# An attention and feed-forward block: VectorE's lows and divisions in pieces, the last pair's sums as columns, an output product behind the token products

## The chip, the cores and the metric

The kernel runs on the 8 cores of one Trainium2 chip. Each core computes one element of the batch of 8, with no traffic between cores. The metric is the device time in microseconds of the slowest core; several executions give a median. A profile shows one execution.

## What is computed

Per core, x has 1024 tokens of 256 features. The reference, cut to what matters:

```python
mod = (silu(c) @ wmod).reshape(6, 1, 256); sa, ca, ga, sb, cb, gb = mod   # ga, gb kept away from 0
h = layernorm(x) * (1 + ca) + sa
# attention on h: its own layernorm, down projections to 128, 16 heads of 64, rope on q and k
attn = softmax(q @ k.T / 8)                  # 1024 x 1024 for each head
x = x + ga * (concat(attn @ v) @ w_out.T + h)
h = layernorm(x) * (1 + cb) + sb
# feed-forward: weights plus scaled outer products of 16 tokens (tokens 1 to 16 of h)
m1 = even[:4] x odd[:4];  m2 = even[4:] x odd[4:]
y = gelu(h @ (W1 + scale * m1).T + b1) @ (W2 + scale * m2).T + b2
x = x + gb * y
```

## The kernel before

The 16 heads are taken as NP = 8 pairs, one head on partitions 0 to 63, the other on 64 to 127. The queries and keys are split into a high part (rounded) and a low part (the rest), so that three fast products make a precise one. Each of the 8 pair steps has two kinds of score product. The maxima products (line 458) give scores of high parts with queries on the partitions; VectorE reduces them (line 1053), and a transposition and a small DMA put the negative maxima into `mrows`. The scores proper (lines 620, 625) have keys on the partitions; `mrows` is added by a fourth product; ScalarE takes the exponential into `Pt` (line 806). The value products (line 655) accumulate `Pt` into `O`. The softmax sums are not made there: GpSimd adds the `Pt` tiles up in `acc` (line 927, 14 additions per pair), and `sum_rows` (line 473) multiplies `acc` by ones, which gives the sums on all partitions of a head.

The division comes a step later. For pairs 0 to 5 ScalarE copies the sums out, SyncE (`finish`) lays them out over the partitions as `cs` by DMA, VectorE takes 16 reciprocals per partition (`invert`, line 1061), SyncE writes them to DRAM and reads them back broadcast as `rb`, and VectorE multiplies `VS` by `rb` (`normalise`, line 1066). For pairs 6 and 7 `own_sums` does without DMA: VectorE takes the reciprocals of the rows (line 1078) and multiplies (line 1085), a quarter of the tokens at a time.

A step is 8 batches of 4 slots. Slots 0 and 1 of a batch are each one key tile's scores for both heads, slot 3 the value products of the two tiles of the batch before. All other work has a place: `STEP` is a list of (slot, what, number) that gives TensorE's extra work at each slot, and at once the whole order of VectorE's work in the step. MAX2 are the last six maxima of this pair, ROPE and LOW make the next pair's rotated keys and queries and their low parts (`low`, line 1046, kind 0 is k, 1 is q), MAX1 are the first ten maxima of the next pair, at slots 15 to 31. VectorE works in that order and TensorE in its own; products for VectorE go round three M banks, so TensorE can be ahead of VectorE by three banks, of which one maxima unit takes two. Scores go round four T banks. `Pt` holds eight tiles.

The last step has its own list, `LAST`, and then `TAIL`: sums of pairs 6 and 7, the output projection in quarters of 256 tokens (`out`, line 483, 32 matmul instructions, 64 rows for two quarters), layer norm (`norm`, whose inverse root is GpSimd's, placed among its additions by `ROOT_AT`), transposition (`turn`, line 493), the token diagonals `D_sb` (`spread`, line 1109), their broadcast by TensorE (`lora`, line 501), with which VectorE updates and splits W1 and W2 (`add_lora`), and the two feed-forward products (`ffn1`, `ffn2`, line 508). `low_of_h3` (line 1145) makes the low part of the turned tokens. A float32 product is two matmul instructions.

Of the kernel before, what the change touches and what calls it, by code (L numbers as in the profile page):

```python
# [19 lines left out]
H, DH = 16, 64  # L20
R = 128
HID = 1024
P = 128
NP = H // 2
NT = S // P
# [18 lines left out]
PV = 2 * NT  # L44

# [38 lines left out]
ROOT_AT = (14,)  # L84
# [16 lines left out]
def taken_by_act(what, p):  # L101

    return what in ("turn", "v", "rows1", "rows2") or what == "sum" and p < NP - 1


def m_unit(p, what, n):

    pair = {"max1": p + 1, "rows1": p + 1, "sum": p - 1}.get(what, p)
    return ({"max1": "max", "max2": "max", "rows1": "rows", "rows2": "rows", "own_sum": "sum"}.get(what, what), pair, n)
# [6 lines left out]
TAIL = [("sum", 1), ("norm", 1), ("ffn1", 0), ("out", 2), ("norm", 2), ("turn", 1), ("lora", 2), ("lora", 3), ("out", 3),  # L116
        ("turn", 2), ("norm", 3), ("ffn1", 1), ("ffn2", 0), ("ffn1", 2), ("turn", 3), ("ffn2", 1), ("ffn1", 3),
        ("ffn2", 2), ("ffn2", 3), ("ffn2", 4)]


def m_order():
# [12 lines left out]
    return units + [(what, NP - 1, n) for what, n in TAIL if what not in ("norm", "turn", "ffn1")]  # L134
# [37 lines left out]
def build(nc, x, w_pair, w_swap, w_v, w_down, w_out, w1, w2, ln_cols, b1_cols, b2, lora_scale,  # L172
# [7 lines left out]
    with ctx:  # L180
# [44 lines left out]
        mx = sb("mx", [P, NHALF, NT])  # L225
        sodd = sb("sodd", [P, KD, 2 * LORA])
# [72 lines left out]
        own_inv, x1_done = sem("own_inv"), sem("x1_done")  # L299
# [7 lines left out]
        def _(sp):  # L307
# [33 lines left out]

            for p in range(NP):
# [12 lines left out]
                if p == NP - 1:  # L355
# [15 lines left out]
        def _(pe):  # L371
# [95 lines left out]
            def sum_rows(p, half):  # L467

                bank, ready = (t_bank, t_ready) if p < NP - 2 else (m_bank, m_ready)
                bank = bank("sum", p, half)  # L470
# [869 lines left out]
```

## Time and profile before

| | us |
|---|---|
| median of 3 runs | 550.63 |
| lowest and highest | 547.31, 550.68 |
| the profiled execution | 546.28 |
| its span on the slowest core (core 1) | 544.7 |
| spans of the eight cores | 537.2 to 544.7 |
| TensorE busy | 499.6 (92%) |
| VectorE busy | 367.9 (68%) |
| GpSimd busy | 315.9 (58%) |
| ScalarE busy | 230.3 (42%) |

Times in the profile are microseconds from the span's start. PE is TensorE (PEld its weight loads), DVE VectorE, ACT ScalarE, POOL GpSimd, SP SyncE. L458 is line 458 of the kernel. The granted clock is TensorE's, as a share of its full 2.4 GHz. An idle time in brackets names what ended it.

### The profile page before, as it was taken

The numbers are of one execution on the slowest core, as the hardware profiler recorded it, in microseconds if no ns is written. First come the engines' busy times: TensorE is split into PE (matmuls) and PEld (weight loads), VectorE is DVE, ScalarE is ACT, GpSimd is POOL, SyncE is SP. The second block draws the span as 40 slices with busy tenths as digits, with TensorE's granted clock in tenths as the row PEclk, the third lists the DMA queues.
The fourth block names the chain that finished last, engine by engine and source line by source line (L and its number), as shares of the span: only waits on it lengthen the run. The fifth ranks groups of instructions, "written<-read, shape, count | busy, mean of one in ns | idle before, by whom it ended". The sixth has DMA issues, their size and how long they took to land.

```text
span 544.7 us, 7598 instructions; the slowest of 8 cores (537.2 to 544.7 us)
## 1 busy us (share of the span) xinstructions
PE 499.6 (92%) x2792; PEld 300.3 (55%) x2792; DVE 367.9 (68%) x601; ACT 230.3 (42%) x452; POOL 315.9 (58%) x157
## 2 busy tenths in 40 slices
PE   5889899999799979997998999799979999599997
PEld 4646555555445535553544455445535457188997
DVE  3788695667756756765667567856757774698742
ACT  1355436435345434353344345345425431153560
POOL 2269177967865785786669656965776980300000
PEclk8999999999899989997999799989979999799999
DMA  8400300010201020020002010101010500000001
GB/s 241 132 0 1 97 2 0 2 40 2 51 0 40 1 49 27 14 50 0 39 2 51 0 40 2 39 1 41 2 39 2 231 1 1 1 2 0 20 20 40
DMA packets 11588, 18.03 MB, mean 33 GB/s; under 512 B 4896, under 2 KB 8480, under 8 KB 11040
## 3 DMA queue, kind: packets, MB, share of 16 engines
q1 hardware_dynamic: 10608, 15.90, 9.5%
q10 hardware_dynamic: 944, 1.64, 1.0%
q8 instruction: 23, 0.38, 0.3%
q14 instruction: 13, 0.11, 0.1%
HBM read 12.13 MB, written 1.10 MB: 24 GB/s over the span
## 4 chain that ended last, share of the span: by engine, by line
PE 65%; DVE 16%; DMA 11%; issue 3%; ACT 2%; ACTq 1%; SPq 1%; POOL 1%; DVEq 0%
PE O L655 16%; PE T L620 10%; PE M L414 9%; PE M L458 5%; PE M L483 5%; DVE mxp L1053 5%; DMA rb<-inverse_sums 5%; PE T L508 4%; PE M L508 4%; PE T L625 4%; DVE q_low L1046 3%; DVE VS L1066 3%; DMA mrows<-top 2%; PE T L473 2%; PE T L441 2%
## 5 line engine op out<-in xcount | busy, mean ns | idle before, releaser
L927 POOL TENSOR_TENSOR acc<-acc,Pt 128x1024 f32<-128x1024 f32 x96 | 232.6, 2423 | 102.3 <-ACT Pt L806 93.4
L1053 DVE TENSOR_REDUCE mxp<-M 128x1 f32<-128x512 f32 x256 | 160.6, 681 | 105.3 <-PE M L458 105.0
L806 ACT ACTIVATE Pt<-T 128x512 f32<-128x512 f32 x256 | 136.7, 599 | 186.9 <-PE T L625 185.6
L655 PE MATMUL O<-Pt,Vp 128*64 128x512 f32 x512 | 133.5, 645 | 0.0
L458 PE MATMUL M<-k_high,q_high 64*128 64x512 f32 x256 | 69.7, 457 | 20.4 <-DVE mxp L1053 20.3
L458 PEld LDWEIGHTS M<-k_high,q_high 64*128 64x128 f32 x256 | 32.3, 187 | 78.1 <-DVE mxp L1053 41.5
L655 PEld LDWEIGHTS O<-Pt,Vp 128*64 128x64 f32 x512 | 34.2, 144 | 66.2 <-issue 51.4
L620 PE MATMUL T<-q_high,k_high 64*128 64x512 f32 x256 | 58.8, 415 | 0.0
L625 PE MATMUL T<-mrows,spread 64*128 64x512 f32 x256 | 56.7, 403 | 2.1 <-DMA mrows<-top 1.8
L620 PE MATMUL T<-q_high,k_low 64*128 64x512 f32 x256 | 55.9, 397 | 0.0
L620 PE MATMUL T<-q_low,k_high 64*128 64x512 f32 x256 | 55.9, 397 | 0.0
L927 POOL TENSOR_TENSOR acc<-Pt 128x1024 f32<-128x1024 f32 x16 | 38.9, 2434 | 20.2 <-ACT Pt L806 20.0
L858 POOL TENSOR_TENSOR rstd<-ve,neg_half 128x4 f32<-128x4 f32 (+1 forms) x8 | 7.8, 972 | 61.6 <-DVE ve L959 61.6
L625 PEld LDWEIGHTS T<-mrows,spread 64*128 64x128 f32 x256 | 29.1, 189 | 9.7 <-DMA mrows<-top 5.6
L620 PEld LDWEIGHTS T<-q_high,k_high 64*128 64x128 f32 x256 | 26.0, 191 | 12.2 <-issue 9.3
L620 PEld LDWEIGHTS T<-q_high,k_low 64*128 64x128 f32 x256 | 29.0, 189 | 4.7
L620 PEld LDWEIGHTS T<-q_low,k_high 64*128 64x128 f32 x256 | 29.0, 189 | 4.1
L483 PE MATMUL M<-wo,VS 128*128 128x256 f32 x128 | 28.2, 380 | 0.8 <-DVE VS L1085 0.8
L483 PEld LDWEIGHTS M<-wo,VS 128*128 128x128 f32 x128 | 24.2, 190 | 4.9 <-issue 1.7
L1066 DVE TENSOR_TENSOR VS<-VS,rb 128x1024 f32<-128x1024 f32 x6 | 14.4, 2407 | 13.0 <-DMA rb<-inverse_sums 13.0
L731 ACT ACTIVATE VS<-O 128x512 f32<-128x512 f32 x16 | 9.6, 598 | 27.1 <-PE O L655 27.1
L1040 DVE TENSOR_TENSOR rot<-M,swapped 128x512 f32<-128x512 f32 x28 | 19.4, 691 | 1.0
(169 smaller groups left out, 734.1 us busy)
## 6 DMA issues: line engine op xcount, KB each, us to landing
Vp<-VS SPq DMA_DIRECT2D x8, 512.0 KB, 3.0
rb<-inverse_sums SPq DMA_DIRECT2D x12, 256.0 KB, 4.2
w_sb<-in_w SPq DMA_DIRECT2D x2, 1024.0 KB, 9.2
xt<-in_x SPq DMA_DIRECT2D x2, 512.0 KB, 5.9
VS<-in_w_mod ACTq DMA_DIRECT2D x1, 1024.0 KB, 13.8
wp<-in_w_pair SPq DMA_DIRECT2D x8, 128.0 KB, 4.0
cos_sin<-in_rope SPq DMA_DIRECT2D x1, 1024.0 KB, 14.0
wo<-in_w_out SPq DMA_DIRECT2D x1, 1024.0 KB, 6.1
```

The source lines that it names most:

```text
L414: mm = pe.matmul(bank[:, :], weights(w, kind), (c_h, c_l)[m][:, kind, cols], start=(i == 0), stop=(i == len(PASSES) - 1))
L458: pe.matmul(bank[:, :], q_high[p % 2][head(h), t * P:(t + 1) * P], k_high[p % 2][head(h), half * HALF:(half + 1) * HALF], start=True, stop ...
L483: mm = pe.matmul(bank[:, t * D:(t + 1) * D], VS[:, f, (TPQ * q + t) * P:(TPQ * q + t + 1) * P], wo[:, f, :], start=(f == 0), stop=(f == NP ...
L508: mm = pe.matmul(bank[:, cols], of(weights[w], k), of(moving[m], k), start=(k == 0 and i == 0), stop=(k == n - 1 and i == len(PASSES) - 1))
L620: pe.matmul(banks[h][:, :], keys[head(h), kk], queries[head(h), q], start=(n == 0), stop=False)
L625: pe.matmul(banks[h][:, :], spread[head(h), :], mrows[head(h), q], start=False, stop=True)\
L655: mm = pe.matmul(OB[DH * h:DH * h + DH, :], Vp[u][:, k, DH * h:DH * h + DH], Pt[:, (2 * i + h) % P_RING, :], start=(k == 0), stop=(k == NT ...
L806: act.activation(Pt[:, j % P_RING, :], bank[:, :], ACT.Exp, scale=SCALE).then_inc(t_used, 1)
L927: pool.tensor_tensor(sl, Pt[:, before:before + 2, :] if k == 1 else sl, Pt[:, j % P_RING:j % P_RING + 2, :], ALU.add).then_inc(add_done, 1)
L1040: dve.tensor_tensor(rot[:, kind, cols], bank[:, :], swapped[:, kind, cols], ALU.add).then_inc(m_used, 1)
L1053: dve.tensor_reduce(mxp[:, part, at, m % 2:m % 2 + 1], filled("max", p, n, h)[:, :], AX.X, ALU.max)\
L1066: dve.tensor_tensor(VS[:, p, :], VS[:, p, :], rb[:, :], ALU.mult).then_inc(norm_done, 1)
```

## The change

In a pair step VectorE's order is new: `invert` comes first, ahead of the lows; each low is made in two halves of 512 columns, with a maxima unit between one and the next; the division is two halves, one behind the sixth and one behind the eighth MAX1. Pair 6 is now summed and divided as the pairs before it. Pair 7's sums become columns: `column_sums` multiplies tiles of `acc` by one column of ones, VectorE takes 8 reciprocals per partition, and `inverse_rows` spreads them as rows into a PSUM bank, by which VectorE multiplies `VS`. In `LAST` and `TAIL` the first output quarter moves from slot 26 to 23, the second from slot 26 to behind the first two token products, these to behind the second column sums, and the low part of the first turned tokens behind the token additions. GpSimd's root of the first quarter goes from before tile 14 to before tile 12. The loads of W1 and W2 move from the last step to the beginning. The diff, cut to its core (the lists that drive the engines follow from it):

```diff
+NORMED = 2 * (NP - 1)
...
 LOW, INVERT, NORMALISE = ([(None, what, n) for n in range(count)]
-                          for what, count in (("low", 2), ("invert", 1), ("normalise", 1)))
+                          for what, count in (("low", 4), ("invert", 1), ("normalise", 2)))
...
 STEP = MAX2[:2] + ROPE[:1] + SUM[:1] + MAX2[2:4] + ROPE[1:2] + SUM[1:] + MAX2[4:] + ROPE[2:3] + ROWS2 + ROPE[3:] + \
-       LOW[:1] + MAX1[:1] + LOW[1:] + INVERT + MAX1[1:5] + NORMALISE + MAX1[5:8] + MAX1[8:9] + ROWS1 + MAX1[9:]
+       INVERT + LOW[:1] + MAX1[:1] + LOW[1:2] + MAX1[1:2] + LOW[2:3] + MAX1[2:3] + LOW[3:] + MAX1[3:6] + \
+       NORMALISE[:1] + MAX1[6:8] + NORMALISE[1:] + MAX1[8:9] + ROWS1 + MAX1[9:]
...
-LAST = [(slot, "max2", n) for n, slot in enumerate((0, 1, 3, 4, 5, 7), EARLY)] + \
-       [(10, "rows2", 1), (10, "sum", 0), (14, "sum", 1), (22, "own_sum", 0), (26, "out", 0), (None, "norm", 0),
-        (26, "out", 1), (30, "turn", 0), (None, "spread", 0), (31, "lora", 0), (31, "lora", 1)]
+OWN_LAST = [(slot, "max2", n) for n, slot in enumerate((0, 1, 3, 4, 5, 7), EARLY)]
+LAST = OWN_LAST[:2] + SUM[:1] + OWN_LAST[2:5] + SUM[1:] + OWN_LAST[5:] + \
+       [(10, "rows2", 1), (None, "invert", 0), (None, "normalise", 0), (None, "normalise", 1), (19, "column", 0),
+        (22, "inverse", 0), (23, "out", 0), (None, "norm", 0), (30, "turn", 0), (None, "spread", 0)]
...
-ROOT_AT = (14,)
+ROOT_AT = (12,)
...
-    return what in ("turn", "v", "rows1", "rows2") or what == "sum" and p < NP - 1
+    return what in ("turn", "v", "rows1", "rows2") or what == "sum"
...
-TAIL = [("sum", 1), ("norm", 1), ("ffn1", 0), ("out", 2), ("norm", 2), ("turn", 1), ("lora", 2), ("lora", 3), ("out", 3),
-        ("turn", 2), ("norm", 3), ("ffn1", 1), ("ffn2", 0), ("ffn1", 2), ("turn", 3), ("ffn2", 1), ("ffn1", 3),
-        ("ffn2", 2), ("ffn2", 3), ("ffn2", 4)]
+TAIL = [("column", 1), ("lora", 0), ("lora", 1), ("h3_low", 0), ("out", 1), ("norm", 1), ("inverse", 1), ("ffn1", 0),
+        ("turn", 1), ("lora", 2), ("lora", 3), ("out", 2), ("norm", 2), ("ffn1", 1), ("turn", 2), ("ffn2", 0), ("out", 3),
+        ("norm", 3), ("ffn1", 2), ("turn", 3), ("ffn2", 1), ("ffn1", 3), ("ffn2", 2), ("ffn2", 3), ("ffn2", 4)]
...
+            sp.wait_ge(base_done, 2)
+            sp.dma_start(w1_sb[:, :, :], w1).then_inc(w12_in, 16)
+            sp.dma_start(w2_sb[:, :, :], w2).then_inc(w12_in, 16)
...
                     sp.wait_ge(pv_done, PV * p + 1)
                     sp.dma_start(wo[:, :, :], w_out).then_inc(wo_in, 16)
-                    sp.dma_start(w1_sb[:, :, :], w1).then_inc(w12_in, 16)
-                    sp.dma_start(w2_sb[:, :, :], w2).then_inc(w12_in, 16)
-                if 0 < p < NP - 1:
+                if p > 0:
                     finish(p - 1)
...
                 pe.wait_ge(add_done, ADDS * p + (half + 1) * ADDS // 2)
                 for h in range(2):
                     mm = pe.matmul(bank[DH * h:DH * h + DH, :], ones[:, 0:DH],
                                    acc[:, p % 2, h, half * HALF:(half + 1) * HALF], start=True, stop=True)
-                mm.then_inc(ready, 1)
+                mm.then_inc(t_ready, 1)
+
+            def column_sums(half):
+
+                bank = m_bank("column", NP - 1, half)
+                pe.wait_ge(add_done, ADDS * (NP - 1) + (half + 1) * ADDS // 2)
+                for h in range(2):
+                    for a in range(TPH):
+                        mm = pe.matmul(bank[:, TPH * h + a:TPH * h + a + 1],
+                                       acc[:, (NP - 1) % 2, h, half * HALF + a * P:half * HALF + (a + 1) * P],
+                                       ones[:, 0:1], start=True, stop=True)
+                mm.then_inc(m_ready, 1)
+
+            def inverse_rows(half):
+
+                bank = m_bank("inverse", NP - 1, half)
+                pe.wait_ge(m_used, M_AT["column", NP - 1, half] + 1)
+                for a in range(TPH):
+                    for h in range(2):
+                        mm = pe.matmul(bank[DH * h:DH * h + DH, a * P:(a + 1) * P],
+                                       columns[:, half, TPH * h + a:TPH * h + a + 1].broadcast_to([P, DH]),
+                                       ident[:, :], start=True, stop=True)
+                mm.then_inc(m_ready, 1)
 
             def out_proj(q):
                 bank = m_bank("out", NP - 1, q)
                 pe.wait_ge(wo_in, 16)
-                pe.wait_ge(norm_done, NP - 2 + QUARTERS + q + 1)
+                pe.wait_ge(norm_done, NORMED)
...
 
-            def low(p, kind):
-
+            def low(p, n):
+
+                kind, cols = n // 2, slice(n % 2 * HALF, (n % 2 + 1) * HALF)
                 dve.wait_ge(hi_done, 2 * (p - 1) + 1 + kind)
...
 
-            def normalise(p):
+            def normalise(p, n):
+                cols = slice(n * HALF, (n + 1) * HALF)
                 dve.wait_ge(rb_in, 32 * (p + 1))
                 dve.wait_ge(o_used, 2 * (p + 1))
-                dve.tensor_tensor(VS[:, p, :], VS[:, p, :], rb[:, :], ALU.mult).then_inc(norm_done, 1)
-
-            def own_sums(p, half):
-
-                bank = filled("sum", p, half)
-                if half == 0:
-
-                    dve.wait_ge(norm_done, NP - 2 + QUARTERS * (p - (NP - 2)))
-                dve.wait_ge(o_used, 2 * p + 1 + half)
-                for quarter in range(2):
-                    n = 2 * half + quarter
-                    cols = slice(n * QT, (n + 1) * QT)
-                    inverse = dve.reciprocal(rb[:, cols], bank[:, quarter * QT:(quarter + 1) * QT])
-                    if quarter == 0:
-                        inverse.then_inc(own_inv, 1)
-                        dve.wait_ge(own_inv, 2 * (p - (NP - 2)) + half + 1)
-                    else:
-                        inverse.then_inc(m_used, 1)
-                        dve.wait_ge(m_used, M_AT["sum", p, half] + 1)
-                    dve.tensor_tensor(VS[:, p, cols], VS[:, p, cols], rb[:, cols], ALU.mult)\
-                        .then_inc(norm_done, 1)
+                dve.tensor_tensor(VS[:, p, cols], VS[:, p, cols], rb[:, cols], ALU.mult).then_inc(norm_done, 1)
+
+            def invert_columns(half):
+
+                bank = filled("column", NP - 1, half)
+                dve.reciprocal(columns[:, half, :], bank[:, 0:NT]).then_inc(m_used, 1)
+
+            def normalise_own(half):
+
+                bank, cols = filled("inverse", NP - 1, half), slice(half * HALF, (half + 1) * HALF)
+                dve.wait_ge(o_used, 2 * (NP - 1) + 1 + half)
+                dve.tensor_tensor(VS[:, NP - 1, cols], VS[:, NP - 1, cols], bank[:, :], ALU.mult)\
...
                     elif what == "spread":
                         spread_tokens()
-                    elif what == "lora":
-                        add_lora(n)
-                    elif what == "turn":
-                        low_of_h3(n)
```

## Rows read from the trace of the kernel before

**Rows 1.** The page's first line: span of the slowest core.

```profile
span 544.7 us, 7598 instructions; the slowest of 8 cores (537.2 to 544.7 us)
```

**Rows 2.** Stretches: us; busy PE, PEld, DVE, ACT, POOL; granted clock, DMA share, GB/s.

```profile
59.50:105.60 46.10, 44.70 (x257) 26.03 (x257) 31.55 (x51) 23.57 (x50) 31.52 (x15) 1.00 0.01 2
...
157.10:207.60 50.50, 46.69 (x260) 24.28 (x258) 33.81 (x50) 22.32 (x44) 36.07 (x17) 0.97 0.09 25
...
259.30:310.70 51.40, 47.57 (x260) 24.90 (x258) 34.14 (x50) 22.32 (x44) 36.00 (x17) 0.93 0.09 24
...
300.70:306.40 5.70, 5.68 (x17) 2.46 (x17) 1.76 (x3) 1.91 (x6) 3.09 (x2) 0.53 0.00 0
```

**Rows 3.** Chain that ended last, step 4 and tail: start us, us, what.

```profile
293.18 4.62 DMA rb<-inverse_sums
...
491.63 1.72 PE M L501 x4
```

**Rows 4.** VectorE's timeline in step 4: start, us, what, [idle before <-releaser].

```profile
282.33 1.22 DVE L1046 TENSOR_TENSOR k_low<-rot,k_high 128x1024 fp32r<-128x1024 f32 x1
...
287.83 2.73 DVE L1046 TENSOR_TENSOR q_low<-rot,q_high 128x1024 fp32r<-128x1024 f32 x1
290.48 0.24 DVE L1061 RECIPROCAL rc<-cs 128x16 f32<-128x16 f32 x1
290.64 4.80 DVE L1053 TENSOR_REDUCE mxp<-M 128x1 f32<-128x512 f32 x8
...
297.82 2.24 DVE L1066 TENSOR_TENSOR VS<-VS,rb 128x1024 f32<-128x1024 f32 x1 [2.37 <-DMA rb<-inverse_sums]
```

**Rows 5.** GpSimd's timeline in the same step.

```profile
284.56 4.91 POOL L927 TENSOR_TENSOR acc<-acc,Pt 128x1024 f32<-128x1024 f32 x2 [2.57 <-ACT Pt L806]
289.42 1.39 POOL L867 CAST wp_h<-wp 128x256 fp32r<-128x256 f32 x1
290.89 0.73 POOL L869 TENSOR_TENSOR wp_l<-wp,wp_h 128x256 fp32r<-128x256 f32 x1
...
294.12 8.16 POOL L927 TENSOR_TENSOR acc<-acc,Pt 128x1024 f32<-128x1024 f32 x3
```

**Rows 6.** TensorE's timeline in the same step.

```profile
288.60 1.94 PE L655 MATMUL O<-Pt,Vp 128*64 128x512 f32 x8
...
291.32 0.50 PE L458 MATMUL M<-k_high,q_high 64*128 64x512 f32 x1 [0.36 <-DVE mxp L1053]
...
292.41 0.59 PE L458 MATMUL M<-k_high,q_high 64*128 64x512 f32 x2
...
300.72 0.79 PE L458 MATMUL M<-k_high,q_high 64*128 64x512 f32 x1 [3.07 <-DVE mxp L1053]
...
303.14 3.38 PE L655 MATMUL O<-Pt,Vp 128*64 128x512 f32 x8
```

**Rows 7.** SyncE's timeline in the same step: the copy of the sums is issued.

```profile
273.55 1.12 SPq L325 DMA_DIRECT2D cs<-sums  x2
```

**Rows 8.** The page's DMA issues: KB each, median us from issue to landing.

```profile
w_sb<-in_w SPq DMA_DIRECT2D x2, 1024.0 KB, 9.2
...
cs<-sums SPq DMA_DIRECT2D x12, 4.0 KB, 2.0
```

**Rows 9.** VectorE's timeline in the last pair: low part of the first turned tokens.

```profile
465.59 2.56 DVE L1145 TENSOR_TENSOR h_l<-h3T,h_h 128x512 fp32r<-128x512 f32 x1 [5.56 <-ACT h_h L716]
```

**Rows 10.** TensorE's timeline: start of the kernel, then the last pair.

```profile
15.74 2.04 PE L552 MATMUL M<-silu_c,VS 128*128 128x1 f32 x16
...
27.87 1.06 PE L540 MATMUL O<-ones 128*128 128x128 f32 x8
...
438.84 1.08 PE L473 MATMUL M<-acc,ones 128*64 128x512 f32 x4
...
444.52 14.05 PE L483 MATMUL M<-wo,VS 128*128 128x256 f32 x64 [0.84 <-DVE VS L1085]
...
470.71 3.75 PE L501 MATMUL M<-D_sb,ones 128*128 128x512 f32 x4 [5.78 <-DVE D_sb L1109]
```

More of the change, by code:

```diff
@@ L133, in m_order @@
                 units.append(m_unit(p, what, n))
-    return units + [(what, NP - 1, n) for what, n in TAIL if what not in ("norm", "turn", "ffn1")]
+    return units + [(what, NP - 1, n) for what, n in TAIL if what not in ("norm", "turn", "ffn1", "h3_low")]
 def t_order():
@@ L225, in build @@
         mx = sb("mx", [P, NHALF, NT])
+        columns = sb("columns", [P, NHALF, NT])
         sodd = sb("sodd", [P, KD, 2 * LORA])
@@ L297, in build @@
             sem(n) for n in ("cs_in", "inv_done", "inv_out", "rb_in", "norm_done"))
-        own_inv, x1_done = sem("own_inv"), sem("x1_done")
+        x1_done = sem("x1_done")
         odd_done, spread_done = sem("odd_done"), sem("spread_done")
@@ L467, in sum_rows @@
             def sum_rows(p, half):
-                bank, ready = (t_bank, t_ready) if p < NP - 2 else (m_bank, m_ready)
-                bank = bank("sum", p, half)
+                bank = t_bank("sum", p, half)
                 pe.wait_ge(add_done, ADDS * p + (half + 1) * ADDS // 2)
@@ L479, in out_proj @@
                 pe.wait_ge(wo_in, 16)
-                pe.wait_ge(norm_done, NP - 2 + QUARTERS + q + 1)
+                pe.wait_ge(norm_done, NORMED)
+                pe.wait_ge(m_used, M_AT["inverse", NP - 1, TPQ * q // TPH] + 1)
                 for t in range(TPQ):
@@ L590, in work @@
                         v_of(*V_UNITS[n])
-                    elif what in ("sum", "own_sum"):
-                        sum_rows(p - 1 if what == "sum" else p, n)
+                    elif what == "sum":
+                        sum_rows(p - 1, n)
+                    elif what == "column":
+                        column_sums(n)
+                    elif what == "inverse":
+                        inverse_rows(n)
                     elif what == "max1":
@@ L632, in step @@
                 else:
-                    pe.wait_ge(lo_done, 2 * p)
+                    pe.wait_ge(lo_done, 4 * p)
                 for batch in range(NT):
@@ L664, in _ @@
             for what, n in TAIL:
-                if what == "sum":
-                    sum_rows(NP - 1, n)
+                if what == "column":
+                    column_sums(n)
+                elif what == "inverse":
+                    inverse_rows(n)
                 elif what == "out":
@@ L1238, in _ @@
                 for slot, what, n in step_items(p):
-                    if what != "turn" and taken_by_act(what, p):
+                    if taken_by_act(what, p):
                         continue
-                    if what == "sum":
-                        own_sums(p - 1, n)
-                    elif what == "own_sum":
-                        own_sums(p, n)
+                    if what == "column":
+                        invert_columns(n)
+                    elif what == "inverse":
+                        normalise_own(n)
                     elif what == "out":
@@ L1265, in _ @@
                     else:
-                        normalise(p - 1)
+                        normalise(p - 1, n)
             for what, q in TAIL:
-                if what == "sum":
-                    own_sums(NP - 1, q)
+                if what == "column":
+                    invert_columns(q)
+                elif what == "inverse":
+                    normalise_own(q)
                 elif what == "lora":
                     add_lora(q)
-                elif what == "turn":
+                elif what in ("turn", "h3_low"):
                     low_of_h3(q)
```

5 lines of the change are left out of this document (3 added, 2 removed).

## Prediction

> **What bounds the kernel now.** I read the page first: one execution with a span of 544.7 us on the slowest core [rows 1], its run 546.28 us, so 1.6 us lie around the span; the median of the runs shown, 550.63, is 4.35 above it. The sum below is a change to that execution, and I add it to the median unscaled. Then the busy time by stretch: the pair without a division, pair step 0, lasts 46.1 us at a granted clock of 1.00, while the two of the six steps 1 to 6 that are shown last 50.5 us at 0.97 and 51.4 at 0.93, and of the other four one is like the first, three like the second [rows 2]. The chain of waits says what the six have in common: it leaves TensorE for the broadcast of the inverse sums (`rb`, 4.62 us) [rows 3]. The timelines of one such step give the rest. VectorE divides at 297.82, when `rb` is there; the maxima behind it in its order wait, and TensorE, with a ring of three M banks, stands for 3.07 us, after an earlier 0.36 [rows 4, 6]. It comes back slow: the granted clock of the next 5.7 us is 0.53, about the lower of its two levels (1.2 of 2.4 GHz), after an idle time of some 3 us [rows 2]; eight value products take 3.38 us where they took 1.94 [rows 6]. Half of those 5.7 us is excess, 2.7, in the four steps with 0.93 granted; in the two with 0.97, in proportion to what is missing from 1.00, I take 1.8: 2.4 on average. One step thus loses 3.07 + 0.36 + 2.4 = 5.8 us, six of them 35.
>
> **The inverse earlier.** `invert` moves ahead of the lows. The sums' copy is issued at 273.55 (1.12) and lands 2.0 later [rows 7, 8], VectorE is through with the rotation when it starts `k_low` at 282.33 [rows 4], so the inverse no longer waits and starts 8.1 us earlier than 290.48. From there to the division it took 297.82 - 290.48 = 7.3 us; that gives `rb` at 289.7, before any piece of the division, which now stands behind the sixth maxima. The 3.07 us and the slow clock behind them have lost their cause.
>
> **The pieces.** A low of 128x1024 costs 1.22 us at 282.33, when GpSimd is idle, and `q_low` 2.73 at 287.83 [rows 4]. GpSimd ran two additions from 284.56 to 289.47; 289.47 plus about 1.1 is where `q_low` ends [rows 4, 5]. A low of 128x512 took 2.56 us at 465.59 [rows 9], where half of 1.22 suggests 0.6 to 0.7. So an operation with two SBUF inputs waits out GpSimd's running one, up to 2.4 us. The other way round the cast took 1.39 while `q_low` ran and ended 0.25 after it, and three additions with a division among them took 8.16, 0.8 more than three of 2.45 (4.91 for two) [rows 5].
>
> The Trainium skill (SBUF — State Buffer, section Who interferes with whom) says that a VectorE instruction with two SBUF inputs contends with a GpSimd instruction that reads SBUF, and that the second to issue blocks fully. By that rule, the trace agrees, and five pieces instead of two blockable operations are five chances to wait where there were two.
>
> I walk one step. First low piece: GpSimd idle, 0.7. First maxima to 287.85 as before. Second piece blocked until 289.47, done 290.0. Two maxima (0.6 each, 4.80 for eight [rows 4]) to 291.2. Third piece asked at 291.2: GpSimd's cast ends 0.25 after the piece, at 290.25, or, if its whole work comes after it, near 290.4; the subtraction takes 0.73, so the next addition starts between 291.0 and 291.2 [rows 5]. This is a race within 0.2 us, and it decides the step. If the piece is let in first (my choice, on the second reading), it ends at 291.9, the maxima bank that TensorE wants at 292.0 to 292.3 (the row at 292.41, less its 0.36 wait in front) is free at 292.5: 0.5 lost. The fourth piece waits out that addition to 294.35 and ends at 294.95, its next bank is free at 295.6 where TensorE is at 293.8: 1.8 lost. The two division pieces wait 0.3 and 1.4, behind TensorE's value products. Lost 2.3 in place of 5.8, in stops too short to resemble the 3.07 that brought the slow clock: 3.5 won per step, 21 over six. Bounds: 5.8 (no piece hurts TensorE) and below zero (the last rival).
>
> **The last pair, first part.** Pair 6's sums go the ordinary way; their four reciprocals and multiplications leave VectorE, which hid them, so nothing is won. SP issues the copies behind `wo`; `rb` may come late by a few us, but the first output product, now at slot 23, follows the value products. Column sums: 16 loads of 128 columns at one moving column; the nearest row is 16 such in 2.04 us, 1.9 from start to start [rows 10], for the 1.0 of a row sum [rows 10]: twice 0.9 = 1.8. Inverse rows: 16 matmuls of 128 columns; the warm-up ones take 1.06 for 8, 1.8 for 16 [rows 10]; as products into alternate halves they may run in pairs like the values (8 of 512 columns in 1.94 [rows 6]; four 128-wide ones take 1.72 [rows 3]), 0.9. I take 1.3, twice 2.6 (1.8 to 3.6). TensorE's work grows by 4.4; the wait of 0.84 before the first output product goes [rows 10].
>
> **The last pair, second part.** Before, TensorE stood 5.78 us for the token diagonals and then ran four products in 3.75 where four took 1.72 [rows 3, 10]; the granted clock was at the lower level there too, and with the values behind them (3.10 for 1.94) that cost 3.2. The change moves an output product (7 us of TensorE) behind the token products and puts a wait on all of GpSimd's sums (the second column sums) in front of them. I date it by the old time plus its own additions. First output product 445 to 452 (14.05 us for two [rows 10]); its variance some 3 us later, 455.2; GpSimd computes the root before its twelfth addition (it was before the fourteenth), so four additions of 2.45 (4.91 for two [rows 5]) start at 456.0 and end at 465.8; with the bias addition, a diagonal or two cutting in about 467. TensorE gets through the scores, turn and values at 462. It stands 5 us, queued behind this are the token products and the output product that could have covered it, and the slow clock follows, about 3. The diagonals, without the low in front (2.56 [rows 9]), are done near 468, no later than the column sums. The old 9.0 is thus replaced by about 8.5. Later, the third norm reaches its turn about 0.8 late, VectorE having the token additions of 7 us before it. Sum: +4.4 - 0.8 - 0.5 + 0.8 = +3.9; bounds +2 to +8, the token products' stop being covered or not.
>
> **W1, W2 early.** Two transfers of 1 MB, 9.2 us each [rows 8], stand on SP's queue between the first V tiles and the pair weights; `base_done` is long reached. They share the engines with the first copies of the maxima's rows, on which the first scores wait: 0 to 3, I take 1.0, once. Nothing waited for them at the end.
>
> Sum: -21 + 3.9 + 1.0 = -16, to 528.6 for the span: 535 against the median.
>
> **Rivals.** (a) The pieces find gaps: losses of a step 0 to 0.8, 5 won per step: -30 + 5 = -25 or, with the full 5.8, -30; 521 to 526. For it: VectorE is idle seconds at a time in the first half of a step; against it: GpSimd works nearly without pause from 284.56 to 302.3 [rows 5]. Chance 0.14. (b) The third piece loses the race, and the clock holds: it waits to 293.45, ends 294.05, the bank is free at 294.65 where TensorE is at 291.9: 2.75 lost; the fourth waits to 296.4, 1.4 lost. 5.8 - 4.15 = 1.65 won per step, -10 + 5 = -5: 546. Chance 0.20. This is what the rule of the Trainium skill named above makes likely for a piece that issues second, if the addition is first. (c) The same race lost, and the clock falls after the 2.75 as it did after 3.07, at its 2.4: each step loses 0.75 instead of gaining, +4.5 + 5 = +9.5: 560. The kernel as a whole is slower from the point where a step wins less than 5/6 = 0.8 us. For it: 2.75 is nearly 3.07, which brought the fall in all six steps; against it: part of the fall would lie under the second stop. With half of the price (1.2) it is 550.6 - 6 x 0.45 + 5 = 553. Chance 0.17. (d) The order changes nothing that decides, the division still waits for `rb`: only if the sums' copy landed after 282.4; it lands near 276.7. 0.02, about 555. My own case has 0.43, and 0.04 is left for what I don't see.
>
> **How the numbers follow.** The likeliest is 535; its own range, with 2.7 to 4.3 won per step and the tail's bounds, is 528 to 542. The range of 8 in 10 takes in (a) and (b) and the half-price part of (c): 520 to 556. Faster by over 1% (below 545): my case, (a) and a third of (b) with some of the rest, 0.64. Within 1%, about what this kernel's measurement can tell: two thirds of (b), half of (c), 0.22. Slower: 0.14.
>
> **What would show it.** TensorE's wait on `mxp` before line 458 falls from 3.1 to under 2 at its longest, and steps 1 to 6 last 47 to 48.5 us at a granted clock near 1.00 (my case); 50 with a longest wait of 2.7 (b), 51 or more at 0.95 or less (c). The wait of VectorE for `rb` is gone, except in the last pair. Low and division pieces are bimodal, near 0.69 and up to 3.0. In the tail TensorE stands some 5 us before the second column sums, released by GpSimd, and its busy time grows by 4 to 5 us without the clock's part. What makes it wrong: the race at 291.2 going the other way, and a clock that falls after stops shorter than 3 us.

## The result: slower, 564 us, and the profile after

The changed kernel takes 563.58 us (median of 4 runs, 560.68 to 566.92) against 550.65 for the kernel before beside it (547.31 to 553.94): ratio 1.0237, 95% interval [1.0153, 1.0321]: slower, though the interval leaves open whether by more than 2%. Some executions of a kernel are slower than its others, with the cores of one die at a lower granted clock; the times of the experiments below are medians without them. The forecast of 535 and its range, 520 to 556, both missed, on the slow side.

The page of the changed kernel, its first line and the groups that matter (line, engine, what, count, then busy us and mean ns of one, then idle time before it and what ended most of that):

```profile
span 561.6 us, 7741 instructions; the slowest of 8 cores (549.0 to 561.6 us)
...
L464 PE MATMUL M<-k_high,q_high 64*128 64x512 f32 x256 | 72.5, 474 | 22.1 <-DVE mxp L1088 21.8
...
L1081 DVE TENSOR_TENSOR q_low<-rot,q_high 128x512 fp32r<-128x512 f32 x14 | 31.2, 2226 | 0.0
...
L1102 DVE TENSOR_TENSOR VS<-VS,rb 128x512 f32<-128x512 f32 x14 | 17.9, 1282 | 6.4 <-DMA rb<-inverse_sums 6.4
```

VectorE's wait for `rb` has shrunk to one, of 6.4 us, in the last pair: the inverse is early, as planned. But TensorE still waits 21.8 us for VectorE's maxima before line 464; it was 20.3 before line 458 in the kernel before. Half a low part of `q`, 512 columns, takes 2226 ns on average.

The stretches of the same core, with the columns of [rows 2]: pair step 0, steps 1 to 5, step 6, and step 4 alone:

```profile
69.53:124.08 54.55, 47.37 (x250) 26.05 (x250) 35.38 (x52) 23.52 (x49) 31.25 (x15) 0.91 0.08 30
124.08:380.71 256.63, 239.15 (x1292) 123.64 (x1290) 186.16 (x265) 111.62 (x220) 176.46 (x81) 0.93 0.08 24
380.71:429.13 48.42, 45.05 (x260) 23.86 (x258) 36.63 (x54) 21.49 (x40) 33.73 (x15) 1.00 0.08 23
...
278.21:329.49 51.28, 47.90 (x260) 24.81 (x258) 37.34 (x54) 22.32 (x44) 35.34 (x17) 0.93 0.08 24
```

Steps 1 to 5 last 51.3 us at a granted clock of 0.93, as the slower ones did before [rows 2]. Step 0 lasts 54.55 at 0.91 where it had 46.10 at 1.00.

Where the time went. The parts are cut at the moments when ScalarE issues the copy of a pair's first maxima rows and, for step 0, of its second ones; each number is the median over the 8 cores of one profiled execution, so a column adds up only roughly. The last three columns are runs 3, 9 and 12, told below.

| stretch | before | after | inverse first | pieces side by side | W in the middle |
|---|---|---|---|---|---|
| step 0, first half | 19.3 | 23.4 | 19.3 | 23.2 | 19.2 |
| step 0, second half | 25.7 | 31.5 | 25.7 | 25.7 | 25.7 |
| steps 1 to 6 | 302.5 | 305.2 | 273.2 | 275.7 | 273.1 |
| from step 7's rows to the end | 132.5 | 133.1 | 132.5 | 134.6 | 134.6 |

After less before: 4.1 + 5.8 + 2.7 + 0.6 = 13.2 us (the medians of the runs differ by 12.9). Step 0, for which the prediction charged only 1.0, holds 9.9 of them.

Step 4 in detail. VectorE (start, us, what, [idle before <-releaser]):

```profile
301.19 0.25 DVE L1096 RECIPROCAL rc<-cs 128x16 f32<-128x16 f32 x1
301.35 0.63 DVE L1081 TENSOR_TENSOR k_low<-rot,k_high 128x512 fp32r<-128x512 f32 x1
305.47 1.29 DVE L1088 TENSOR_REDUCE mxp<-M 128x1 f32<-128x512 f32 x2 [3.50 <-PE M L464]
306.68 2.20 DVE L1081 TENSOR_TENSOR k_low<-rot,k_high 128x512 fp32r<-128x512 f32 x1
308.80 1.28 DVE L1088 TENSOR_REDUCE mxp<-M 128x1 f32<-128x512 f32 x2
310.00 2.82 DVE L1081 TENSOR_TENSOR q_low<-rot,q_high 128x512 fp32r<-128x512 f32 x1
312.74 1.28 DVE L1088 TENSOR_REDUCE mxp<-M 128x1 f32<-128x512 f32 x2
313.94 1.65 DVE L1081 TENSOR_TENSOR q_low<-rot,q_high 128x512 fp32r<-128x512 f32 x1
```

GpSimd in the same step:

```profile
303.42 4.91 POOL L961 TENSOR_TENSOR acc<-acc,Pt 128x1024 f32<-128x1024 f32 x2 [2.59 <-ACT Pt L840]
308.28 0.85 POOL L901 CAST wp_h<-wp 128x256 fp32r<-128x256 f32 x1
309.21 0.73 POOL L903 TENSOR_TENSOR wp_l<-wp,wp_h 128x256 fp32r<-128x256 f32 x1
309.90 2.36 POOL L961 TENSOR_TENSOR acc<-Pt 128x1024 f32<-128x1024 f32 x1
312.41 2.63 POOL L961 TENSOR_TENSOR acc<-acc,Pt 128x1024 f32<-128x1024 f32 x1
```

And TensorE's waits in it, with the products that follow the second, then two stretches of the step with the granted clock:

```profile
313.48 0.50 PE L464 MATMUL M<-k_high,q_high 64*128 64x512 f32 x1 [2.45 <-DVE mxp L1088]
...
316.25 0.79 PE L464 MATMUL M<-k_high,q_high 64*128 64x512 f32 x1 [0.58 <-DVE mxp L1088]
...
316.97 3.68 PE L687 MATMUL O<-Pt,Vp 128*64 128x512 f32 x8
```

```profile
313.50:314.00 0.50, 0.50 (x4) 0.50 (x6) 0.50 (x2) 0.00 (x0) 0.50 (x1) 1.00 0.00 0
314.00:320.70 6.70, 6.12 (x20) 2.12 (x16) 3.98 (x6) 1.08 (x2) 3.38 (x2) 0.50 0.02 4
```

Three of the four pieces end 0.55 us after the end of an addition of GpSimd's: 308.88 after 308.33, 312.82 after 312.26, 315.59 after 315.04. The first meets none and takes 0.63. Together the four take 7.3 us, where the two whole lows took 1.22 + 2.73 = 3.95 [rows 4]. The third piece is asked for at 310.00, 0.10 us after an addition has begun. TensorE waits 2.45 + 0.58 = 3.03 us. The granted clock falls to 0.50 at 314.0, behind the wait of 2.45 and before that of 0.58, and stays there until 320.7 (eight value products take 3.68 us). So the step that should have lost its 5.8 us loses nearly all of it again.

### The profile page after: what moved, and what is told of

It is laid out like the page before. It is cut to its first block, busy times and chain, and to the rows that moved or that the text cites. A ratio compares the mean times of both kernels' runs of the same rounds, so it can differ in the third digit from the quotient of the medians.

```text
span 561.6 us, 7741 instructions; the slowest of 8 cores (549.0 to 561.6 us)
## 1 busy us (share of the span) xinstructions
PE 512.4 (91%) x2848; PEld 310.5 (55%) x2848; DVE 381.2 (68%) x612; ACT 231.9 (41%) x454; POOL 309.9 (55%) x157
## 4 chain that ended last, share of the span: by engine, by line
PE 63%; DVE 19%; DMA 6%; issue 4%; ACT 4%; POOL 2%; ACTq 1%; POOLq 0%
PE O L687 17%; PE M L420 9%; PE T L652 9%; DVE mxp L1088 7%; PE M L464 6%; DVE q_low L1081 5%; PE M L536 4%; PE T L657 4%; DMA VS<-in_w_mod 3%; DMA mrows<-top 3%; PE T L478 3%; PE M L511 2%; PE T L536 2%; DVE k_low L1081 2%; POOL acc L961 2%
## 5 line engine op out<-in xcount | busy, mean ns | idle before, releaser
L1088 DVE TENSOR_REDUCE mxp<-M 128x1 f32<-128x512 f32 x256 | 162.6, 683 | 105.9 <-PE M L464 105.5
L687 PE MATMUL O<-Pt,Vp 128*64 128x512 f32 x512 | 135.1, 653 | 0.0
L464 PE MATMUL M<-k_high,q_high 64*128 64x512 f32 x256 | 72.5, 474 | 22.1 <-DVE mxp L1088 21.8
L652 PE MATMUL T<-q_high,k_high 64*128 64x512 f32 x256 | 56.3, 408 | 0.0
L652 PE MATMUL T<-q_low,k_high 64*128 64x512 f32 x256 | 54.6, 395 | 0.0
L1081 DVE TENSOR_TENSOR q_low<-rot,q_high 128x512 fp32r<-128x512 f32 x14 | 31.2, 2226 | 0.0
L652 PEld LDWEIGHTS T<-q_high,k_low 64*128 64x128 f32 x256 | 27.8, 187 | 4.6
L652 PEld LDWEIGHTS T<-q_low,k_high 64*128 64x128 f32 x256 | 27.5, 186 | 4.1
L873 ACT ACTIVATE hid<-T,b_t 128x256 f32<-128x256 f32 x32 | 13.4, 469 | 35.1 <-PE T L536 35.1
L1102 DVE TENSOR_TENSOR VS<-VS,rb 128x512 f32<-128x512 f32 x14 | 17.9, 1282 | 6.4 <-DMA rb<-inverse_sums 6.4
```

The costliest lines, as they stand in the source:

```text
L464: pe.matmul(bank[:, :], q_high[p % 2][head(h), t * P:(t + 1) * P], k_high[p % 2][head(h), half * HALF:(half + 1) * HALF], start=True, stop ...
L652: pe.matmul(banks[h][:, :], keys[head(h), kk], queries[head(h), q], start=(n == 0), stop=False)
L687: mm = pe.matmul(OB[DH * h:DH * h + DH, :], Vp[u][:, k, DH * h:DH * h + DH], Pt[:, (2 * i + h) % P_RING, :], start=(k == 0), stop=(k == NT ...
L1081: dve.tensor_tensor(dst[p % 2][:, cols], rot[:, kind, cols], high[p % 2][:, cols].bitcast(f32), ALU.subtract)\
L1088: dve.tensor_reduce(mxp[:, part, at, m % 2:m % 2 + 1], filled("max", p, n, h)[:, :], AX.X, ALU.max)\
L1102: dve.tensor_tensor(VS[:, p, cols], VS[:, p, cols], rb[:, cols], ALU.mult).then_inc(norm_done, 1)
```

## The experiments

**1. Order put back, pieces kept.**

```diff
-       INVERT + LOW[:1] + MAX1[:1] + LOW[1:2] + MAX1[1:2] + LOW[2:3] + MAX1[2:3] + LOW[3:] + MAX1[3:6] + \
-       NORMALISE[:1] + MAX1[6:8] + NORMALISE[1:] + MAX1[8:9] + ROWS1 + MAX1[9:]
+       LOW[:2] + MAX1[:1] + LOW[2:] + INVERT + MAX1[1:5] + NORMALISE + MAX1[5:8] + MAX1[8:9] + ROWS1 + MAX1[9:]
```

> The changed kernel with VectorE's order in a pair put back to that of the kernel before (low pieces, one row of maxima between them, inverses behind them), so that no low piece waits behind a row of maxima; the rearranged end and the early W1 and W2 stay. Theory A (the order costs): the low pieces that VectorE now issues behind rows of maxima meet GpSimd's work, which stretches them to 2.2 to 2.8 us; with the old order the first step (from the first maxima to the second pair's) goes back by about 5 us, the five steps after it by about 2 us in all, 563 - 7 = 556 us, a ratio to the kernel before of about 1.01. The stop of VectorE on rb (2.37 us) is back in each step. Theory B (the order is even, the end and the early loads cost it all): 563 us stay, ratio 1.02.

Measured: 569.79 us, ratio 1.0363 [1.0319, 1.0407]. Both theories missed. Step 0's second half is back at 25.7 us, as theory A had it, but the six steps grow from 305.2 us to 318.6 (medians of the cores). VectorE's timeline in step 4 shows why:

```profile
313.84 4.41 DVE L1101 TENSOR_TENSOR VS<-VS,rb 128x512 f32<-128x512 f32 x2 [2.09 <-DMA rb<-inverse_sums]
```

The wait for `rb` is back, and the two halves of the division, which now stand together where GpSimd adds without pause, take 2.2 us each; whole, it was 2.24 in all [rows 4]. TensorE waits 4.95 us behind them, and the step, from 275.40 to 329.46, lasts 54.1 us. So the old order is no cure once the division is cut: its early inverse is what the new order is good for.

**2. W1 and W2 in the last step again, nothing else.**

```diff
-            sp.wait_ge(base_done, 2)
-            sp.dma_start(w1_sb[:, :, :], w1).then_inc(w12_in, 16)
-            sp.dma_start(w2_sb[:, :, :], w2).then_inc(w12_in, 16)
...
                     sp.dma_start(wo[:, :, :], w_out).then_inc(wo_in, 16)
+                    sp.dma_start(w1_sb[:, :, :], w1).then_inc(w12_in, 16)
+                    sp.dma_start(w2_sb[:, :, :], w2).then_inc(w12_in, 16)
```

> The changed kernel with the loads of W1 and W2 back in the last step, behind wo; nothing else differs. Theory A (the early loads stand in the way of the first maxima rows): the transfer of the first rows falls from 4.5 us back to about 1.7, TensorE's 3.69 us wait for it goes, and 3 to 5 us come back: about 559 us, ratio 1.015. Theory B (the first step's loss is all VectorE's order): 563 us, ratio 1.02.

Measured: 566.98 us, ratio 1.0303 [1.0274, 1.0333]: the time of neither theory, and nothing is won. The mechanism of theory A is there (the first rows land in 1.66 us, and step 0's first half is back at 19.2), but the end, from step 7's rows on, grows from 133.1 us to 141.0 (medians of the cores). The last pair's transfers now stand behind these loads, VectorE gets to the column inverses late, and TensorE waits for them:

```profile
458.97 1.98 PE L497 MATMUL M<-ident,columns 128*64 128x128 f32 x16 [5.76 <-DVE columns L1105]
```

Runs 8 and 12 settle this.

**3. The kernel before, with the inverse first; lows and division whole.**

```diff
-       LOW[:1] + MAX1[:1] + LOW[1:] + INVERT + MAX1[1:5] + NORMALISE + MAX1[5:8] + MAX1[8:9] + ROWS1 + MAX1[9:]
+       INVERT + LOW[:1] + MAX1[:1] + LOW[1:] + MAX1[1:6] + NORMALISE + MAX1[6:8] + MAX1[8:9] + ROWS1 + MAX1[9:]
```

> The kernel before with one edit: VectorE's inverse first in a pair and one row of maxima more before the normalisation; the lows stay whole and everything else is as before. Theory A (the division waits for rb only because it stands too early, and moving it is worth what the prediction gave to it): the 2.37 us wait for rb and TensorE's 3.07 us wait for maxima go, about 4 us in each of six or seven steps, 550.6 - 28 = 522 us, ratio 0.95. Theory B (the time is given back, since the q low then starts beside GpSimd's addition and takes 3 us or more): 545 to 553 us, ratio 0.99 to 1.005.

Measured: 519.12 us, ratio 0.9434 [0.9403, 0.9466]. Theory A, and a little more than it. The stretches of this run (step 1, steps 2 to 6):

```profile
113.37:158.91 45.54, 44.98 (x260) 24.38 (x258) 34.27 (x50) 22.34 (x44) 35.36 (x16) 1.00 0.09 28
158.91:386.44 227.53, 225.12 (x1294) 121.42 (x1290) 171.01 (x250) 110.83 (x216) 179.43 (x79) 1.00 0.09 26
```

Each step lasts 45.5 us at a clock of 1.00, with TensorE busy for 45.0 of them. VectorE and TensorE in a step:

```profile
273.16 1.16 DVE L1046 TENSOR_TENSOR k_low<-rot,k_high 128x1024 fp32r<-128x1024 f32 x1
...
278.50 2.73 DVE L1046 TENSOR_TENSOR q_low<-rot,q_high 128x1024 fp32r<-128x1024 f32 x1
...
288.30 2.46 DVE L1066 TENSOR_TENSOR VS<-VS,rb 128x1024 f32<-128x1024 f32 x1
```

```profile
281.89 0.49 PE L458 MATMUL M<-k_high,q_high 64*128 64x512 f32 x1 [0.25 <-DVE mxp L1053]
```

The whole `q` low meets an addition here too, and the division another. Their 2.73 and 2.46 us leave TensorE a wait of 0.25 and no slow clock. This edit of the order (the inverse first, and with it one row of maxima more ahead of the division; the two were not tried apart) thus wins 31 us against the kernel before, and the changed kernel, with the same early inverse, takes 44 us more than this one.

**4. GpSimd's cast earlier in the changed kernel.**

```diff
-SPLIT_AT = 8
+SPLIT_AT = 4
```

> The changed kernel with the place at which a pair's split is issued moved from 8 to 4, so that GpSimd casts and subtracts earlier, and its additions don't start as the third low piece does. Theory A (the race between the third low piece and GpSimd's addition decides a step): the 2.45 us wait of TensorE for maxima in steps 1 to 5 goes, each becomes like the last one, 48.3 us instead of 51.3 at a granted clock near 1.00: 563 - 15 = 548 us, ratio 0.995. Theory B (the low pieces meet GpSimd wherever it stands): steps of 51 us and more at 0.93, 563 us.

Measured: 565.89 us, ratio 1.0252 [1.0181, 1.0323]: theory B. The cast is out of the way, and the pieces (2.19, 1.67, 2.12 us) still meet one addition each. TensorE's waits and the stretches behind the second one and of the whole step:

```profile
310.70 0.49 PE L464 MATMUL M<-k_high,q_high 64*128 64x512 f32 x1 [1.31 <-DVE mxp L1088]
313.93 0.79 PE L464 MATMUL M<-k_high,q_high 64*128 64x512 f32 x1 [1.75 <-DVE mxp L1088]
```

```profile
313.93:319.50 5.57, 5.57 (x15) 2.09 (x17) 2.15 (x4) 0.00 (x0) 1.58 (x1) 0.50 0.01 3
276.56:327.76 51.20, 47.79 (x260) 24.71 (x258) 36.76 (x55) 22.33 (x44) 34.85 (x17) 0.93 0.08 24
```

1.31 + 1.75 = 3.06 us, nearly the sum of 2.45 + 0.58, the same slow clock and the same step. The third piece, asked for 1.44 us after an addition has begun, is held more briefly, the fourth longer. So a shorter stop at the third piece, on which the prediction hung, does not save a step when the fourth stops longer; a step in which that piece gets in ahead of the addition was not run.

**5 and 6. Pieces without rows between them, and halves of the division**, each alone on top of run 3. In 5, `count` of "low" is 4 and each piece has 512 columns, in 6 the same for "normalise":

```diff
+       INVERT + LOW[:2] + MAX1[:1] + LOW[2:] + MAX1[1:6] + NORMALISE + MAX1[6:8] + MAX1[8:9] + ROWS1 + MAX1[9:]
```

```diff
+       INVERT + LOW[:1] + MAX1[:1] + LOW[1:] + MAX1[1:6] + NORMALISE[:1] + MAX1[6:8] + NORMALISE[1:] + MAX1[8:9] + ...
```

> The kernel before with the inverse first (the kernel that took 519 us, steps of 45.5 us), and in it only the two low parts cut into halves: four subtractions of 512 columns, two and two in the places of the whole ones. Theory A (a subtraction that meets one of GpSimd's additions lasts until that one has ended, whatever its size, so each piece can pay once where the whole pays once): the second half of the q low meets GpSimd again, VectorE comes 0.7 to 2.4 us late to its rows of maxima, TensorE waits about 2 us there and its clock falls below 1.00, steps of 48 to 51 us: 540 to 555 us, ratio 0.98 to 1.01. Theory B (cutting costs only the fixed part of an instruction, some 0.1 us, and what cost the changed kernel its time was the rows of maxima between the pieces): 519 to 522 us, ratio 0.943 to 0.948.

> The kernel before with the inverse first (519 us), and in it only the normalisation cut into halves, with two rows of maxima between them as in the changed kernel. Theory A (each half pays for one of GpSimd's additions, which stand close there): two halves of about 2.2 us each instead of one of 2.46, 2 us more of VectorE's time in each step, and TensorE waits for a part of it: 525 to 535 us, ratio 0.955 to 0.97. Theory B (VectorE has the slack there): 519 us, ratio 0.943.

Measured: 522.50 us, ratio 0.9513 [0.9456, 0.9571], and 517.04, ratio 0.9423 [0.936, 0.9486]. Theory B both times, in run 5 just above its 519 to 522: lows cut but kept side by side cost 3.4 us by the medians (the intervals of the two ratios just touch), a cut division costs nothing. In run 5 the two `q` halves take 2.99 us together (whole 2.73):

```profile
278.66 2.99 DVE L1047 TENSOR_TENSOR q_low<-rot,q_high 128x512 fp32r<-128x512 f32 x2
```

In run 6 the halves take 1.93 and 2.53 us, but VectorE had time in hand there (it waited 1.09 us for TensorE's products just before the first half), and TensorE waits 0.20 us at most.

**7 and 8. The changed kernel with whole lows and a whole division**, in the order of run 3; in 8 also W1 and W2 in the last step as in run 2.

> The changed kernel with whole low parts and a whole normalisation again and the order inverse, k low, one row of maxima, q low, five rows, normalisation; the rearranged end and the early W1 and W2 stay. Theory A (the pieces carry the whole loss): steps of 45.5 us at a granted clock of 1.00 as in the kernel before with the inverse first, and the end and the early loads add 0 to 4 us: 519 to 523 us, ratio 0.943 to 0.95. Theory B (the rearranged end and the early loads have a part of their own in the loss): 530 us or more, ratio above 0.96.

> As the run before it in this group (the changed kernel with whole pieces), with W1 and W2 loaded in the last step again, so that against the kernel before it has the inverse first and the rearranged end alone. Theory A (the early loads hold up the first maxima rows by 3 us): 3 us less than with early loads, about 519 us. Theory B (the late loads meet the last pair's transfers as much as the early ones meet the first pair's): the same as with early loads within 2 us.

Measured: 525.25 us, ratio 0.9572 [0.9507, 0.9638], and 527.02, ratio 0.9597 [0.9519, 0.9675]. Whole pieces give back 38 of the 44 us. The remaining 6.1 against run 3 are the end and the two loads, more than the 0 to 4 of run 7's theory A and less than its theory B. Run 8 is even with run 7 within 2 us, as its theory B said. The medians over the cores tell why: with early loads step 0's first half lasts 23.4 instead of 19.3, with late ones the end 139.7 instead of 133.6.

**9. The repair: the changed kernel with its pieces side by side.**

```diff
-       INVERT + LOW[:1] + MAX1[:1] + LOW[1:2] + MAX1[1:2] + LOW[2:3] + MAX1[2:3] + LOW[3:] + MAX1[3:6] + \
+       INVERT + LOW[:2] + MAX1[:1] + LOW[2:] + MAX1[1:6] + \
```

> The changed kernel with all its pieces, its end and its early loads, and one edit in the order: the two k pieces stand side by side, and the two q pieces too, with one row of maxima between the pairs and five behind (the normalisation stays in halves with two rows between). Theory A (rows of maxima between pieces give GpSimd the time to start its next addition, so that three pieces meet one each; side by side they meet one in all): steps of 45.6 us at a clock of 1.00, 527 us, ratio about 0.96. Theory B (the pieces side by side were cheap only with the old end or with the whole normalisation): steps above 48 us, above 545 us, ratio above 0.99.

Measured: 529.29 us, ratio 0.964 [0.9608, 0.9673]: theory A. Stretch of one step, then VectorE and GpSimd in it:

```profile
251.90:297.53 45.63, 44.90 (x260) 24.07 (x258) 35.64 (x54) 22.33 (x44) 35.74 (x17) 1.00 0.09 27
```

```profile
275.08 1.22 DVE L1081 TENSOR_TENSOR k_low<-rot,k_high 128x512 fp32r<-128x512 f32 x2
...
280.40 2.99 DVE L1081 TENSOR_TENSOR q_low<-rot,q_high 128x512 fp32r<-128x512 f32 x2
```

```profile
277.14 4.91 POOL L961 TENSOR_TENSOR acc<-acc,Pt 128x1024 f32<-128x1024 f32 x2 [2.53 <-ACT Pt L840]
282.00 0.85 POOL L901 CAST wp_h<-wp 128x256 fp32r<-128x256 f32 x1
```

Both `k` halves are done before the additions begin. The first `q` half waits for 282.05, the second follows it at once, while GpSimd casts; one meeting in all. In the changed kernel the second `k` half is behind a row of maxima, inside the additions, and behind each later row GpSimd has begun the next one.

**10. The counterpart: run 5 with a row of maxima between each two low pieces**, the changed kernel's order with the old end and the old loads.

> The kernel before with the inverse first and the low parts in halves (522.7 us with the halves side by side), and here with a row of maxima between each two pieces, as the changed kernel has them; whole normalisation, old end, old loads. Theory A (this order alone makes the changed kernel's loss): low pieces of 2.2, 1.7 to 2.8 and 1.7 to 2.1 us, TensorE waits 2.5 us and more for maxima, steps of 51 us at a clock of 0.93, 522.7 + 6 x 5.7 = 557 us less what the end does not lose, so 550 to 558 us, ratio 1.00 to 1.015. Theory B (it needs the early loads and the new end besides): 525 us, ratio 0.955.

Measured: 558.68 us, ratio 1.0161 [1.0121, 1.0202]. Theory A: the order of the pieces alone costs 558.7 - 522.5 = 36.2 us. VectorE's pieces and TensorE's first wait are those of the changed kernel to a hundredth (the second wait is 0.51 us where it had 0.58):

```profile
305.90 2.81 DVE L1048 TENSOR_TENSOR q_low<-rot,q_high 128x512 fp32r<-128x512 f32 x1
...
309.83 1.65 DVE L1048 TENSOR_TENSOR q_low<-rot,q_high 128x512 fp32r<-128x512 f32 x1
```

```profile
309.37 0.49 PE L459 MATMUL M<-k_high,q_high 64*128 64x512 f32 x1 [2.45 <-DVE mxp L1055]
```

**11. Run 3 with both whole lows ahead of all rows of maxima** (`INVERT + LOW + MAX1[:6]`).

> The kernel before with the inverse first and the two whole low parts back to back, ahead of all rows of maxima, where VectorE stood idle for 3 us. Theory A (a subtraction waits for the end of the addition under way): the q low begins at ScalarE's copy, 1 us after GpSimd's first addition began, ends 2.5 to 3 us later, and VectorE is 1 us earlier at the second row than with the q low behind the first; TensorE's short wait of 0.25 us goes: 517 to 519 us, ratio 0.94. Theory B (the first row of maxima comes late now, and TensorE waits for it more than before): 522 to 530 us, ratio 0.95 to 0.965.

Measured: 518.25 us, ratio 0.9426 [0.9388, 0.9464]: theory A, though not to be told from run 3 by its time. The `q` low starts at 275.48, 0.90 us after GpSimd's pair of additions, and ends at 278.04, 1.0 us after the first of them must have (274.58 + 2.45); TensorE waits for no row of maxima in the step:

```profile
275.48 2.56 DVE L1046 TENSOR_TENSOR q_low<-rot,q_high 128x1024 fp32r<-128x1024 f32 x1 [1.81 <-ACT q_high L708]
```

**12. Run 7 with W1 and W2 loaded in the third step.**

```diff
                 if p > 0:
                     finish(p - 1)
+                if p == 2:
+                    sp.dma_start(w1_sb[:, :, :], w1).then_inc(w12_in, 16)
+                    sp.dma_start(w2_sb[:, :, :], w2).then_inc(w12_in, 16)
```

> The changed kernel with whole pieces and the inverse first (526.9 us with W1 and W2 at the start, 527.0 us with them in the last step), here with W1 and W2 loaded in the third step, away from both ends. Theory A (at the start the loads hold up the first rows of maxima by 3 to 5 us, in the last step the last pair's transfers by 5 us): 4 us less, 523 us, ratio 0.95. Theory B (they cost nothing where they stand, and the rearranged end carries the 7.7 us against the kernel before with the inverse first): 527 us, ratio 0.957.

Measured: 521.34 us, ratio 0.9485 [0.9444, 0.9526]: theory A, 3.9 us less than run 7. Against run 3 the rearranged end is left, with 2.2 us, and it costs: 134.6 from step 7's rows against 132.5.

The fastest are runs 3, 6 and 11, 517 to 519 us, all with the old end. They beat both kernels.

## Why the prediction was wrong, step by step

**The old loss and the inverse.** Right. 5.8 us a step were put on the wait for `rb` and the clock behind it. Run 3 takes them away and wins 302.5 - 273.2 = 29.3 over six steps, 4.9 each. On the profiled core that the prediction went by, the one with the longest steps (307.1 for the six), it is 5.6.

**The pieces: the step that failed.** "Lost 2.3 in place of 5.8, in stops too short to resemble the 3.07 that brought the slow clock: 3.5 won per step". The stops were put at 0.5 and 1.8 us and the slow clock behind them at nothing. In step 4 the stops took 2.45 and 0.58, and the step is 51.3 = 45.5 as in run 3 + 3.03 of waits + 2.8 left for the slow clock: 5.8 lost again, and the six steps together took 2.7 us more than before where 21 less were forecast.

Two things in it were wrong. First, the race at 291.2 ("my choice, on the second reading") was lost, by 0.10 us. Second, the clock fell behind a stop of 2.45 us, and in run 4 after stops of 1.31 and 1.75. Rival (c) had this mechanism, at a chance of 0.17: it named the third piece's wait (2.75, measured 2.45), the fall of the clock and steps of 51. That its 560 comes near the 563.6 is partly luck: it put 4.5 us on the six steps (measured 2.7), 3.9 on the end (0.6) and nothing on the pieces of step 0 (5.8). (The "idle seconds" of rival (a) are microseconds.)

The count of chances, "five chances to wait where there were two", stood in the prediction with the rule of the Trainium skill (SBUF — State Buffer, section Who interferes with whom). The trace of step 4 bears it out: of those five pieces four were held up, three of the lows and the second half of the division. What decides is what stands between two pieces. Runs 9 and 10 show it from both sides, -34.3 and +36.2 us.

**The division's halves.** Predicted to wait 0.3 and 1.4 behind TensorE's work; they took 0.68 and 1.63 us in step 4 and did no harm. Run 6 shows that they cost nothing where VectorE has time in hand, run 1 that they do (4.41 us) where it comes late, behind its wait for `rb`.

**Step 0.** The sum charged it nothing for the pieces, though step 0 has low pieces and GpSimd's additions too. Its second half lost 5.8 us through their order (run 9 gives all of it back).

**W1 and W2 early.** Term mis-sized: 1.0 (0 to 3) against 4.1 in step 0's first half and 3.9 in the time by run 12. The place was right: the first rows of maxima landed in 4.51 us (1.66 in run 2), and TensorE stood for them 3.69 us, where it had stood 0.86.

```profile
74.08 0.50 PE L657 MATMUL T<-mrows,spread 64*128 64x512 f32 x2 [3.69 <-DMA mrows<-top]
```

"Nothing waited for them at the end" was true of the old end alone. With the new one, which sends a pair more through the queue behind them, late loads cost as much or more (6.1 us of the end in run 8).

**The end.** Predicted +3.9 (2 to 8); measured +0.6 in the changed kernel, below the range, and 2.2 by run 12. That the sum was not far off is luck in part, since its largest stop was another one. Column sums took 1.92 and 1.95 as priced (1.9), inverse rows 1.09 (priced 1.3). The stop of 5 us before the second column sums did not come; one of 3.07 came before the turn, which the prediction did not have; the slow clock followed it (0.50 from 478 to 481). TensorE, VectorE and GpSimd there:

```profile
453.80 1.92 PE L488 MATMUL M<-ones,acc 128*128 128x1 f32 x16 [0.45 <-POOL acc L961]
457.69 1.09 PE L499 MATMUL M<-ident,columns 128*64 128x128 f32 x16
476.66 0.63 PE L521 MATMUL T<-ident,n2buf 128*128 128x128 f32 x4 [3.07 <-DVE n2buf L999]
482.50 1.95 PE L488 MATMUL M<-ones,acc 128*128 128x1 f32 x16
```

```profile
471.55 4.96 DVE L999 TENSOR_SCALAR n2buf<-xres,mv,rstd 128x256 f32<-128x256 f32 x2 [0.82 <-POOL rstd L892]
476.62 2.79 DVE L1187 TENSOR_TENSOR xres<-xres,mod_rows 128x512 f32<-128x512 f32 x1
479.33 2.32 DVE L1134 TENSOR_SCALAR sodd<-h3T,ls_bc 128x16 f32<-128x16 f32 x1
```

```profile
471.49 10.12 POOL L961 TENSOR_TENSOR acc<-acc,Pt 128x1024 f32<-128x1024 f32 x4
```

Since the root now comes before GpSimd's four last additions, the two normalised blocks wait behind them for 4.96 us where they took 0.74. This delayed what VectorE does there.

## What to carry to other kernels

Where two engines exclude each other, as VectorE's subtractions and GpSimd's additions do here, the price is paid per meeting more than per byte: a piece of 512 columns that meets an addition waits for its end as one of 1024 does, so cutting an operation up pays only if its pieces stand together or fall into the other engine's pauses. Look first at other work between such pieces: here the rows of maxima between them gave GpSimd the time to begin its next addition (runs 9 and 10). A critical transfer's producer (here the inverse) should be moved alone and measured before anything else is bundled with it, as here the bundle hid a gain of 31 us behind a loss of 44.

## What the runs showed of the hardware

A VectorE subtraction with two SBUF inputs that starts during an addition of GpSimd's ended 0.55 us (512 columns) or 1.0 to 1.1 us (1024 columns) after that addition's end, in the meetings of these steps (308.88 after 308.33 above, `q_low` at 290.56 after 289.47 in [rows 4, 5]). That a TENSOR_SCALAR, with a single tensor in SBUF as input beside its scalars, is hit too was not in the prediction. Two groups of VectorE's timeline in the end of the kernel before, with GpSimd idle:

```profile
455.61 0.74 DVE L965 TENSOR_SCALAR n2buf<-xres,mv,rstd 128x256 f32<-128x256 f32 x2 [0.82 <-POOL rstd L858]
...
468.08 0.22 DVE L1106 TENSOR_SCALAR sodd<-h3T,ls_bc 128x16 f32<-128x16 f32 x1
```

Beside additions, in the changed kernel, they took 4.96 (two, each about as long as an addition of 2.45) and 2.32; the size of the operation hardly matters. The Trainium skill (SBUF — State Buffer, section Who interferes with whom) lists tensor_scalar among the operations that can take the port pair shared with GpSimd, in their 2-port modes; the trace agrees in that they were held up, with those 4.96 us, and does not show in which mode they ran. The maxima (TENSOR_REDUCE from PSUM) met the same additions and took 0.67 to 0.69 us, all 256 of run 3.

The granted clock fell to 0.50, the lower of its two levels (1.2 of 2.4 GHz), behind a stop of 2.45 us in step 4 of the changed kernel and with stops of 1.31 and 1.75 in a step of run 4. But in step 6 of the changed kernel it stayed at 1.00 with waits of the length of run 4's (1.30 and 1.76), and that step took 48.4 us instead of 51.3. Nor is it the place in the kernel alone: on core 4 of run 4 each step has stops of 1.3 and 1.75 us, and three of them in a row, each measured from the first stop's end to that of the next step, last 48.47 us at a clock of 1.00, 49.92 at 0.97 and 51.05 at 0.93. So the length of the stops does not tell by itself what the slow clock adds, from nothing to 2.6 us here; what decides stays open.
